# Threshold search in causal top-k attention: a probe target one entry higher, and ScalarE's four probes of a kind in one piece with block copies moved behind them

**Profile.** How to read it: one execution, slowest core, us unless ns; L and a number is a source line. 1 busy time by engine, 2 the same in 40 slices (tenths; PEclk the granted TensorE clock), 3 DMA queues, 4 the chain that set the end, 5 groups by cost and what they waited for, 6 DMA issues and landing times. The chain is left out here.

```text
span 5823.2 us, 88724 instructions
## 1 busy us (share of the span) xinstructions
PE 3902.4 (67%) x22724; PEld 2210.2 (38%) x22724; DVE 3880.8 (67%) x16089; ACT 3159.7 (54%) x5196; POOL 1684.9 (29%) x1119
## 2 busy tenths in 40 slices
PE   6488887776537754775547667767764477577679
PEld 5344443334324432343224433433442234334434
DVE  2222223888678867886778768868886788688831
ACT  1011112787448744885448657856873487478710
POOL 0000001453224322442224234424431244244300
PEclk8788887667556765676656756765675567666789
DMA  2301011001100010001000110010001000100034
GB/s 93 123 37 44 37 44 49 21 17 33 33 11 17 24 42 15 16 21 44 18 11 17 32 35 21 21 43 21 21 21 42 16 16 21 47 21 16 25 127 137
DMA packets 135205, 210.95 MB, mean 36 GB/s; under 512 B 30265, under 2 KB 97349, under 8 KB 130117
## 3 DMA queue, kind: packets, MB, share of 16 engines
q1 hardware_dynamic: 85510, 154.09, 8.0%
q10 hardware_dynamic: 49120, 50.71, 2.5%
HBM read 151.53 MB, written 53.22 MB: 35 GB/s over the span
## 5 line engine op out<-in xcount | busy, mean ns | idle before, releaser
L882 POOL TENSOR_TENSOR near<-side,gap 128x512 f32<-128x512 fp8e4 (+14 forms) x480 | 1070.6, 2247 | 2236.0 <-DVE gap L1265 1500.8
L1044 ACT ACTIVATE junk<-gap,thr 128x512 fp8e4<-128x512 f32 (+14 forms) x960 | 1204.9, 1255 | 313.9 <-DVE thr L1164 272.4
L912 PE MATMUL at_ps_s<-at_kt,at_qt 32*128 32x512 f32 (+3 forms) x2560 | 979.1, 899 | 416.2 <-DVE gap L1132 374.6
L944 PE MATMUL at_ps_o<-pt,v_sb 128*32 128x128 f32 x8704 | 533.2, 323 | 677.2 <-ACT pt L1028 674.1
L1179 DVE MAX8 cand<-near 128x8 f32<-128x128 f32 (+20 forms) x5280 | 931.7, 252 | 79.5 <-POOL near L882 69.7
L1132 DVE TENSOR_SCALAR_CACHE_REDUCE gap<-at_ps_s 128x1024 f32<-128x1024 f32 (+7 forms) x768 | 670.5, 910 | 342.9 <-PE at_ps_s L919 184.1
L1028 ACT ACTIVATE pt<-at_ps_t 128x512 f32<-128x512 f32 x1088 | 629.0, 593 | 374.6 <-PE at_ps_t L932 374.0
L932 PE MATMUL at_ps_t<-at_id_sb,gap 128*128 128x128 f32 x4352 | 776.8, 317 | 0.0
L1044 ACT ACTIVATE side<-gap,thr 128x512 fp8e4<-128x512 f32 (+14 forms) x480 | 601.1, 1252 | 311.2 <-DVE thr L1169 289.9
L1056 ACT ACTIVATE exps<-gap 128x512 f32<-128x512 f32 (+14 forms) x480 | 529.7, 1150 | 382.1 <-DVE gap L1265 380.8
L1265 DVE SCALAR_TENSOR_TENSOR gap<-gap,cut,exps 128x512 f32<-128x512 f32 (+14 forms) x480 | 653.1, 1415 | 107.7 <-DVE flag L1228 76.0
(11 more groups left out here) (167 smaller groups left out, 3632.5 us busy)
## 6 DMA issues: line engine op xcount, KB each, us to landing
f_xt<-xt_d SPq DMA_DIRECT2D x128, 512.0 KB
qk_d<-qk SPq DMA_DIRECT2D x16, 1024.0 KB, 3.9
xin<-x SPq DMA_DIRECT2D x16, 512.0 KB, 4.0
xt_d<-xt ACTq DMA_DIRECT2D x16, 512.0 KB, 2.7
h_xt<-xt_d ACTq DMA_DIRECT2D x4, 2048.0 KB, 14.2
w_sb<-wqk SPq DMA_DIRECT2D x8, 1024.0 KB, 6.7
at_kt<-qk_d SPq DMA_DIRECT2D x8, 1024.0 KB, 6.7
at_qt<-qk_d SPq DMA_DIRECT2D x128, 64.0 KB, 2.8
```

What stands on the lines that cost most here:

```text
L882: nc.gpsimd.tensor_tensor(near[:, r % 2, 0:n], side[:, r, 0:n], gap_of(s, r, n), ALU.mult).then_inc(near_ready, 1)
L912: mm = pe.matmul(ps_s[:, ch % 2, k:k + w], qt[rows, s % 4], kt[rows, k0 + k:k0 + k + w], start=True, stop=not diagonal, skip_group_check=True)
L944: mm = pe.matmul(ps_o[HD * r:HD * (r + 1), 0:P], v_sb[:, j], pt[:, b % 2, bass.ts(r, P)], start=(j == 0), stop=(j == plan.tile[s]), skip_g ...
L1044: nc.scalar.activation(signs, gap_of(s, r, N), ACT.Sign, bias=thr[:, s % 3, r:r + 1], scale=-ODD, accum_out=sums[:, s % 2, n, r:r + 1], sa ...
```

**Timings so far.**

| what | value |
|---|---|
| time, median of 3 runs | 5817.92 us (5817.31 to 5822.56) |
| profiled execution, its own time | 5824.95 us |
| its span | 5823.2 us |
| TensorE busy | 3902.4 us (67%) |
| VectorE (DVE) busy | 3880.8 us (67%) |
| ScalarE (ACT) busy | 3159.7 us (54%) |
| GpSimd (POOL) busy | 1684.9 us (29%) |

**Computes.**

```python
draft = einsum('bhqd,bhkd->bhqk', qr, kr) + causal            # 32 heads, 2048 x 2048
_, draft_indices = top_k(draft, num_remain)                    # num_remain = 2048 - int(2048 * 0.9) = 205
mask = full(neg).at[..., draft_indices].set(0.0)               # and causal
attn = softmax(qr @ kr.T / sqrt(HD) + mask)
out = (attn @ v) @ Wo.T
# ffn: H = xn @ W.T + b, plus a small gated low-rank term
```

**Modification.**

`AIM` goes from 8.5 to 9.5 entries over the limit, for the first guess (in the host's table) and for both corrections. The first run of a tile's blocks becomes half of them instead of an eighth, and TensorE puts all remaining score pairs of tile k+1 between the blocks of that run, instead of only the first. ScalarE no longer puts copies between probes: the probes n=0 come first, then the exponentials with the first run of copies between them, then the probes n=1, then the second run of copies, then the probes n=2 with the last exponential after the first of them, then the third run.

```diff
-AIM = KEEP + 8.5
+AIM = KEEP + 9.5
...
             n = plan.tile[s] + 1
-            return [range(0, n // 8), range(n // 8, 3 * n // 4), range(3 * n // 4, n)]
+            return [range(0, n // 2), range(n // 2, 3 * n // 4), range(3 * n // 4, n)]
...
                     if 0 <= k - 2 < NB:
                         turn_inverse(k - 2)
-                        blocks(k - 2, block_runs(k - 2)[0], ahead[:1])
+                        blocks(k - 2, block_runs(k - 2)[0], ahead)
                         spread_inverse(k - 2)
-                        ahead = ahead[1:]
+                        ahead = []
                     for piece in ahead:
                         scores(*piece)
...
+                def mixed(items, s, run):
+                    left = list(run)
+                    for m, item in enumerate(items):
+                        item()
+                        take = -(-len(left) // (len(items) - m))
+                        for j in left[:take]:
+                            copy_block(s, j)
+                        left = left[take:]
+                    for j in left:
+                        copy_block(s, j)
+
                 for k in range(NB + 3):
                     runs = block_runs(k - 2) if 0 <= k - 2 < NB else [(), (), ()]
                     here = 0 <= k < NB and plan.search[k]
-                    probes = [[lambda r=r, n=n: probe(k, n, r) for r in range(R)] if here else [] for n in range(3)]
-                    if 0 <= k - 1 < NB:
-                        early = R - 1 if plan.search[k - 1] else R
-                        probes[0] += [lambda r=r: weights(k - 1, r) for r in range(early)]
-                        probes[2][1:1] = [lambda r=r: weights(k - 1, r) for r in range(early, R)]
-                    if 0 <= k - 1 < T:
-                        probes[1][2:2] = [lambda: copy_forward(k - 1)]
+                    before = 0 <= k - 1 < NB
+                    early = R - 1 if before and plan.search[k - 1] else R
+                    if here:
+                        for r in range(R):
+                            probe(k, 0, r)
                     if 0 <= k - 2 < NB:
                         copy_inverse(k - 2)
-                    for n in range(3):
-                        left = list(runs[n])
-                        for m, item in enumerate(probes[n]):
-                            item()
-                            take = -(-len(left) // (len(probes[n]) - m))
-                            for j in left[:take]:
-                                copy_block(k - 2, j)
-                            left = left[take:]
-                        for j in left:
-                            copy_block(k - 2, j)
-                        if n == 0 and 0 <= k - 2 < NB:
-                            copy_share(k - 2)
-                        if n == 0 and k - 4 >= 0:
-                            store(k - 4)
-                        if n == 0 and 0 <= k - 2 < T:
-                            store_forward(k - 2)
+                    mixed([lambda r=r: weights(k - 1, r) for r in range(early)] if before else [], k - 2, runs[0])
+                    if 0 <= k - 2 < NB:
+                        copy_share(k - 2)
+                    if k - 4 >= 0:
+                        store(k - 4)
+                    if 0 <= k - 2 < T:
+                        store_forward(k - 2)
+                    if here:
+                        for r in range(R):
+                            probe(k, 1, r)
+                    if 0 <= k - 1 < T:
+                        copy_forward(k - 1)
+                    mixed([], k - 2, runs[1])
+                    if here:
+                        probe(k, 2, 0)
+                    if before:
+                        for r in range(early, R):
+                            weights(k - 1, r)
+                    if here:
+                        for r in range(1, R):
+                            probe(k, 2, r)
+                    mixed([], k - 2, runs[2])
```

**Predicted.** The prediction took VectorE, busy 78%, to set the pace in the attention stage, waiting mostly for ScalarE's second probes and TensorE's scores. 5818 - 90 (order) - 75 (bisections) = about 5655 us; it predicted 5660 us, range 5500 to 5830.

**Outcome.** The kernel now needs 2.5% more time.

The changed kernel takes 5961.45 us (median; 5961.4 to 5966.34), the kernel before 5820.24 us in the same session. The ratio is 1.0247 (95% interval 1.0231 to 1.0263): 2.5% slower, where 5660 us and faster had been forecast.

The account below looks back on a forecast made before the run.

Parts of the forecast that it names:

- the order: Attention stage: the new order of work between TensorE and ScalarE was worth about -90 us.
- The bisections: VectorE's slow path: aim 9.5 was to give three bisections instead of four, about 75 us each, so -75 us.
- The wait for the second probes: VectorE's second correction waits 213.8 us in 107 steps; with probes in one piece, 150 us of it was counted as gained.
- The interlocked scores: TensorE's later score pairs stand behind work needing ScalarE's copies; VectorE's score wait grows 0.5 us in 120 steps, 60 us lost.
- The flag of bad rows: Raised behind the second run of copies, so now later; counted against the change, with no size given.
- The case named for the other side: New aim fails in six heads, not four, and interlocked scores eat the order's gain: about 5940 us; slower given 0.12.

**Why the prediction was wrong.**

The change made the kernel 2.5% slower (ratio 1.0247, interval 1.0231 to 1.0263). Two effects of opposite sign are in it. The higher aim alone made it 4.1% faster (5576.71 us), and the new order of the work costs 383 us on top of that, 6.6% of the time before. The forecast had the aim gain 75 us and the order gain 90 us: 150 us less waiting for the second probes (n=1), 60 us more waiting for the scores. Taken one by one, in the order in which they were added, by ratios to the kernel before:

| kernel | ratio | step from the one above |
|---|---|---|
| before | 1 | |
| aim 9.5 alone | 0.9589 | -239 us |
| + first run of half the blocks, all score pairs between them | 1.0295 | +411 us |
| + probes n=0 in one piece, their copies behind | 1.0114 | -105 us |
| + probes n=1 in one piece, second run of copies behind | 0.9884 | -134 us |
| + third run of copies behind the probes n=2 (the changed kernel) | 1.0247 | +211 us |

The main cause of the loss is therefore twofold: the longer first run with the score pairs between its blocks, +411 us, and the third run of copies behind the last probes, +211 us. The steps depend on their order: the third run behind the probes alone, on the kernel before with the new aim, cost 342 us.

1. **The bisections: right direction, size missed.** Three were expected in place of four, -75 us. There was one, and the aim alone gave -239 us, 80 us each. The 75 us for one were sound. The number of failing heads was a guess from the centre of the window; nothing in the profile gives it, since it depends on the data.

2. **The wait for the second probes: 150 of its 213.8 us were to go, and it rose to 227.3 us.** It was taken as a cost of the copies between the probes. Putting the probes in one piece did gain, 105 us for the first kind and 134 us for the second. But the copies now stand ahead of the probes n=1, in a run in which each transpose stands behind a score pair, and each pair behind VectorE's reads. ScalarE comes late to these probes: it waits 52.0 us for their guess, against 272.4 us before, and instead 523.7 us for turned blocks, against 374.0 us. It works its queue in order, so waits of the copies became waits of the probes. The Trainium skill, "Trainium Architecture — The Big Picture", section "Inside one NeuronCore", says that each engine has its own stream of instructions and meets the others only through semaphores. The trace agrees: the probe is held by nothing of its own, only by the work ahead of it, of which one copy stood 5.55 us in a step of the changed kernel.

3. **The interlocked scores: the step that failed by most, 60 us set down and 411 us measured.** The pairs between the blocks were seen to wait for ScalarE's copies, and were priced as a longer wait of VectorE for the scores. With only the half run and the pairs added to the new aim, that wait stayed as it was: the two largest rows of it, for the products and for the causal block, are 285.3 us together, against 283.6 with the aim alone. It was the copies that waited for the pairs: ScalarE's wait for turned blocks rose from 374.9 to 883.1 us, and VectorE's wait for the probes behind these copies from 217.4 to 626.8 us, 409 us more, as much as the kernel lost. In the changed kernel the two rows are 328.2 us, 45 more than before, which is near the 60 by luck: most of that rise came with the second run of copies behind the probes n=1 (291.9 to 329.9 us), not with the interlock.

4. **The third run behind the last probes: left out of the sum, a failed step too.** It cost 211 us. Scores of a new tile go into the gap buffer (the tile's scores in SBUF, as gaps below the row maximum) of the tile four before it, once all blocks of that tile are turned, and the kernel keeps at most two turned blocks in PSUM. Where the third run has three or four blocks, the last ones wait for copies behind three probes. VectorE waited 267.9 us for that, 64 times, which is once for each tile of nine blocks or more. One such step of the changed kernel, ScalarE, TensorE and VectorE:

```profile
4174.59 1.79 ACT L1044 ACTIVATE side<-gap,thr 128x1792 fp8e4<-128x1792 f32 x1
...
4176.38 1.06 ACT L1028 ACTIVATE pt<-at_ps_t 128x512 f32<-128x512 f32 x2
```

```profile
4169.53 1.97 PE L932 MATMUL at_ps_t<-at_id_sb,gap 128*128 128x128 f32 x8
4177.01 0.66 PE L944 MATMUL at_ps_o<-pt,v_sb 128*32 128x128 f32 x8 [5.50 <-ACT pt L1028]
4177.59 1.12 PE L932 MATMUL at_ps_t<-at_id_sb,gap 128*128 128x128 f32 x4
```

```profile
4178.86 1.22 DVE L1148 TENSOR_SCALAR_CACHE_REDUCE gap<-at_ps_s 128x1024 f32<-128x1024 f32 x1 [4.29 <-PE at_ps_t L932]
```

   Two blocks are turned at once (eight transposes at 4169.53), the third only when the last probe is done and the first of the two is copied, and VectorE reads right behind it. Freeing the buffer is not worth all of that wait: with a third run of two blocks, still behind the probes, the wait was gone, and 112 of 342 us came back. The rest shows as waits for later value products (VectorE's output product waited 158.8 us in 120 steps, against 49.9 us in 16 with the aim alone), for later probes (319.1 us against 217.4) and for scores (353.8 us against 283.6). That kernel also had one or two copies more between the probes n=1, and their part in it is not known. The Trainium skill, "Perfetto Trace Analysis", section "Optimization Strategy", says that a gap which repeats through a stretch of the kernel can mean too little SBUF or PSUM for the next tile. The trace agrees as to the repeated gap, 64 times at 4.2 us in the mean; here the buffers are as before, and a later release made them too few.

5. **The flag of bad rows: seen, and small.** It was to be raised later; its wait is 93.1 us in 56 steps, and it is back at 2.3 us when the second run is put back. It is already paid in the 134 us that the probes n=1 gained.

The case named for the other side, 5940 us, came near the measured time by luck: it had six bisections in place of four, and an order that still gained 30 us. The bisections went down to one and the order cost 383 us.

What stays open: how much of the 411 us comes from TensorE's clock, described below, and how much from the length of the first run apart from the pairs between its blocks. No kernel took these apart. TensorE was busy for 4165.6 us with the half run and the pairs alone, against 3898.1 us with the aim alone. In one such step ScalarE waited 3.99 us for a turned block, and the value product and the transposes just before it took 0.66 and 1.12 us at the lower level of the clock, where the kernel before has 0.42 and 0.66 us for the same work at the upper; by these rows the clock is an estimated 0.7 us of that wait.

**What to carry to other kernels.**

On an engine that works its queue in order, taking work out from between urgent instructions gains only if it goes where its inputs are long ready; ask of each moved copy what it waits for, and of each engine that feeds it the same, until the circle closes. A copy that frees one of two slots also decides when everything behind these slots is released, so a run that is put behind other work should be no longer than the slots, and even then its last consumer comes later. Where a rare slow path costs 80 us a time and depends on the data, count it before and after as a term of its own: here it hid most of a 6.6% loss.

**What the hardware showed that was not expected.**

TensorE was slower in the kernels with the half first run, for the same work. Its mean granted clock was 0.657 to 0.668 in the four kernels that have the half run, and 0.693 to 0.701 in the four that have the short one, the slow one with the third run behind the probes among them (0.696). The group of transposes of the kernel with the half run and the pairs alone and, after it, of the one with only the third run moved:

```profile
L932 PE MATMUL at_ps_t<-at_id_sb,gap 128*128 128x128 f32 x4352 | 981.9, 377 | 0.0
```

```profile
L932 PE MATMUL at_ps_t<-at_id_sb,gap 128*128 128x128 f32 x4352 | 810.2, 327 | 0.0
```

Stretches of single steps show the two levels. The columns are TensorE (PE) busy, its weight loads (PEld), VectorE, ScalarE and GpSimd busy, the granted clock (PEclk), the DMA share and GB/s. First the kernel before, then the one with the half run and the pairs alone:

```profile
2384.80:2386.00 1.20, 1.04 (x13) 0.50 (x5) 1.04 (x4) 1.20 (x1) 0.88 (x1) 1.00 0.00 0
2387.60:2391.30 3.70, 3.69 (x14) 1.39 (x18) 2.79 (x13) 3.70 (x7) 3.70 (x2) 0.50 0.02 4
```

```profile
4198.50:4204.50 6.00, 5.41 (x20) 2.10 (x20) 4.67 (x16) 2.05 (x3) 5.16 (x2) 0.50 0.02 4
```

Where score pairs are made, alone (second line) or between transposes and value products (third line), the granted clock is 0.50, the lower level of 1.2 GHz, though matmuls fill 3.69 of 3.70 and 5.41 of 6.0 us. In the kernel before it was also 0.50 to 0.52 from 2378.7 to 2383.0 us, while TensorE turned blocks and multiplied them with the values right behind a score pair. Then TensorE stood idle for 1.60 us, and from 2383.0 to 2386.0 us the clock was 1.00, or 2.4 GHz; four transposes take 0.63 us there, against 1.12 us at the lower level. From 2407.2 to 2418.0 us, with only transposes and value products, it was 1.00 too, with matmuls in 7.30 of 10.8 us. So in these stretches, pairs put between the blocks also put the transposes and value products around them into the low clock. What sets the clock was not tested.
